# A two-layer graph kernel: order of the layer-norm steps at the first and last row chunk, the accumulator of one chunk, and the last chunk in halves

### What does this kernel compute?

```python
h = jnp.maximum(_layernorm(x, axis=-1), 0.0)
x = x + (h @ W[:, :128].T + (adj @ h) @ W[:, 128:].T + b)          # first layer
h = jnp.maximum(_layernorm(x, axis=-1), 0.0)
g = jax.nn.relu(jnp.matmul(adj, jnp.matmul(h, W1)) + b1)           # second layer
g = jax.nn.relu(jnp.matmul(adj, jnp.matmul(g, W2)) + b2)
return x + g
```

### Which lines change?

Five things, all in the order of the steps. First chunk: `apply_weights(0)` comes two slabs earlier on TensorE, the sum with the base and the statistics of its rows come inside chunk 0's last block instead of at its end and in the next chunk, and ScalarE's deviation and normalisation in chunk 2 come four and three slabs earlier; the last self term is made three slabs earlier. Last chunk: `apply_weights`, output, statistics, variance, deviation and shift come one to four slabs earlier, and the normalisation is spread over five slabs instead of four. Chunk 8 (`ON_SIDE`, the second sweep's first) accumulates onto what stands in `side_acc`, so that the side sum of chunk 7 isn't stored and added back, and ScalarE instead of VectorE copies the sum. In the last chunk the matmuls of the last three slabs run first for columns 0 to 511 and then for 512 to 1023, with a semaphore between. The last output half is finished and stored in two pieces of 256 columns, and the step before it on VectorE comes one slab later.

```diff
+ON_SIDE = CHUNKS
-LATE_STATS = {7: range(0, 3), 9: range(3, 6), 10: range(6, SLABS)}
+LATE_STATS = {5: range(0, 3), 6: range(3, 6), 7: range(6, SLABS)}
+LATE_NORM = {11: range(0, 2), 12: range(2, 4), 13: range(4, 5), 14: range(5, 6), 15: range(6, SLABS)}
+BY_HALVES = 3
+LAST_PIECES = [slice(0, R // 2)], [slice(R // 2, R * 3 // 4), slice(R * 3 // 4, R)]
...
         def side_chunks(c):
-            return sum(1 for _, _, runs in chunks[:c] if has_side(runs))
+            return sum(1 for k, (_, _, runs) in enumerate(chunks[:c]) if has_side(runs) and k != ON_SIDE - 1)
... ScalarE
-                nc.scalar.activation(s_buf[:], lead_acc[:, c % 2], ACT.Copy).then_inc(sum_ready, 1)
+                acc = side_acc[:] if c == ON_SIDE else lead_acc[:, c % 2]
+                nc.scalar.activation(s_buf[:], acc, ACT.Copy).then_inc(sum_ready, 1)
...
-                if has_side(runs):
+                if has_side(runs) and c != ON_SIDE - 1:
...
-                    if u == 14:
+                    if u == (14 if b < CHUNKS - 1 else 12):
                         save_self(b)
...
                     if c == 2:
-                        if slab == 5:
+                        if slab == 1:
                             deviation(ln1_unit(0), range(SLABS))
-                        if 7 <= slab <= 14:
-                            norm_x1(0, range(slab - 7, slab - 6))
+                        if 4 <= slab <= 11:
+                            norm_x1(0, range(slab - 4, slab - 3))
...
-                        if late == 11:
+                        if late == 9:
                             deviation(ln1_unit(c), range(SLABS))
-                        if 12 <= late <= 15:
-                            norm_x1(c, range(2 * late - 24, 2 * late - 22))
+                        if late in LATE_NORM:
+                            norm_x1(c, LATE_NORM[late])
                 else:
+                    if c == ON_SIDE + 1 and slab == 3:
+                        save_sum(ON_SIDE)
... VectorE
-                dve.wait_ge(slab_used, SLABS * lead_ends[c])
+                if c == final and some == cols(0):
+                    dve.wait_ge(first_half_summed, 1)
+                else:
+                    dve.wait_ge(slab_used, SLABS * lead_ends[c])
...
-                    if slab == PAIR * CHUNKS - 1:
+                    at = slab - SLABS * lead_ends[0]
+                    if at == 5:
                         first_output(0)
+                    if at in LATE_STATS:
+                        x1_stats(0, LATE_STATS[at])
+                    if at == 7:
+                        variance(ln1_unit(0), range(SLABS))
                 elif c < CHUNKS:
                     if c == 2:
-                        if slab == 1:
-                            x1_stats(0, HALF_CHUNK[0])
                         if slab == 2:
-                            x1_stats(0, HALF_CHUNK[1])
-                            variance(ln1_unit(0), range(SLABS))
-                        if slab == 6:
                             row_shift(ln1_unit(0), range(SLABS))
...
-                        if late == 6:
+                        if late == 5:
                             first_output(c)
...
-                        if late == 10:
+                        if late == 7:
                             variance(ln1_unit(c), range(SLABS))
-                        if late == 11:
+                        if late == 9:
                             row_shift(ln1_unit(c), range(SLABS))
                 elif c > CHUNKS:
-                    if slab == 2 and not ends_with_extra(c - 1):
+                    if slab == 2 and not ends_with_extra(c - 1) and c - 1 != ON_SIDE:
                         finish_sum(c - 1)
...
-                    if slab == 6 and c > 2 * CHUNKS:
+                    if slab == (7 if c == final else 6) and c > 2 * CHUNKS:
                         relu_plus_x1(c - 1).then_inc(out_ready, 1)
...
-                relu_plus_x1(final, cols(half), half).then_inc(last_out_ready, 1)
+                for piece in LAST_PIECES[half]:
+                    relu_plus_x1(final, piece, half).then_inc(last_out_ready, 1)
... TensorE
-                if c == 0:
+                if c == ON_SIDE:
+                    accs = [(LEAD[1], side_acc[:], False)]
+                elif c == 0:
...
+            def last_slabs(blk, acc, g):
+                for half in range(HALVES):
+                    for u in range(SLABS - BY_HALVES, SLABS):
+                        if half == 0:
+                            pe.wait_ge(rest_ready, blk.n * SLABS + (u + 1))
+                        for w, a in ((g_high, a_high), (g_high, a_rest), (g_rest, a_high)):
+                            mm = nc.tensor.matmul(acc[:, cols(half)], w[:, g, u], a[:, u % DEPTH, cols(half)],
+                                                  start=False, stop=False, skip_group_check=True)
+                        if half == 1:
+                            mm.then_inc(slab_used, 1)
+                    if half == 0:
+                        mm.then_inc(first_half_summed, 1)
...
-                    if u == 10:
+                    if u == (10 if b < CHUNKS - 1 else 7):
                         self_term(b)
-                    if slab == SLABS * lead_ends[0] + 3:
+                    if slab == SLABS * lead_ends[0] + 1:
                         apply_weights(0)
...
-                    if c == CHUNKS - 1 and slab == late_slab + 2:
+                    if c == CHUNKS - 1 and slab == late_slab + 1:
                         apply_weights(c)
```

More of the change, by code:

```diff
@@ L241, in build @@
         slab_used = sem("slab_used")
+        first_half_summed = sem("first_half_summed")
         first_slab_loaded = sem("first_slab_loaded")
@@ L363, in _ @@
                 run_chunk(sp, c, load_block)
-            for half in range(HALVES):
-                sp.wait_ge(last_out_ready, half + 1)
-                sp.dma_start(out_rows[chunks[final][1], :, cols(half)], o_buf[:, final % 2, cols(half)]
+            pieces = [*LAST_PIECES[0], *LAST_PIECES[1]]
+            for k, piece in enumerate(pieces):
+                sp.wait_ge(last_out_ready, k + 1)
+                sp.dma_start(out_rows[chunks[final][1], :, piece], o_buf[:, final % 2, piece]
                              ).then_inc(last_out_stored, 16)
-            sp.wait_ge(last_out_stored, 16 * HALVES)
+            sp.wait_ge(last_out_stored, 16 * len(pieces))
         @block.gpsimd
@@ L845, in product_block @@
                 for u in range(SLABS):
+                    if c == final and u >= SLABS - BY_HALVES:
+                        continue
                     pe.wait_ge(rest_ready, blk.n * SLABS + (u + 1))
@@ L856, in product_block @@
                         steps_after(c, blk.slab + u)
+                if c == final:
+                    last_slabs(blk, lead_acc[:, c % 2], LEAD[sweep])
+            def last_slabs(blk, acc, g):
[10 more added lines that the diff above has]
+                        mm.then_inc(first_half_summed, 1)
             def steps_after(c, slab):
```

### Where does the old version spend its time?

How to read it: one execution, slowest core, us unless ns; L and a number is a source line. 1 busy time by engine, 2 the same in 40 slices (tenths; PEclk the granted TensorE clock), 3 DMA queues, 4 the chain that set the end, 5 groups by cost and what they waited for, 6 DMA issues and landing times.

```text
span 2181.1 us, 27281 instructions
## 1 busy us (share of the span) xinstructions
PE 2166.1 (99%) x9820; PEld 1797.2 (82%) x9820; DVE 1664.4 (76%) x1744; ACT 1418.0 (65%) x1552; POOL 18.4 (1%) x40
## 2 busy tenths in 40 slices
PE   8999999999999999999999999999999999999999
PEld 7888888888888888888788888888888888888887
DVE  8998878786775765866778686777786777777798
ACT  8898776675665654755766565666675666656675
POOL 0000000000000000000000000000000000000000
PEclk9999999999999999999999999999999999999999
DMA  9998887686765665766877676777676767778795
GB/s 367 367 355 337 306 309 290 250 305 253 265 252 217 243 228 192 270 239 215 300 273 297 233 293 234 271 264 270 256 294 254 270 249 290 268 269 309 293 354 205
DMA packets 84978, 600.32 MB, mean 275 GB/s; under 512 B 9440, under 2 KB 9440, under 8 KB 13856
## 3 DMA queue, kind: packets, MB, share of 16 engines
q1 hardware_dynamic: 80208, 579.90, 71.5%
q0 software_dynamic: 4688, 19.34, 2.4%
HBM read 590.81 MB, written 8.39 MB: 275 GB/s over the span
## 4 chain that ended last, share of the span: by engine, by line
PE 94%; DVE 3%; ACT 2%; DMA 1%; issue 0%; SPq 0%; ACTq 0%
PE lead_acc L850 51%; PE side_acc L850 27%; PE work_ps L850 14%; DVE a_rest L619 2%; PE work_ps L796 2%; ACT a_high L460 1%; DMA a_ring<-in_adj_t 1%; PE side_acc L796 1%; DVE g_rest L623 0%; ACT h_all L418 0%; PE work_ps L789 0%; DVE stats L562 0%; DVE mean_var L571 0%; DVE o_buf L655 0%; ACT h_all L488 0%
## 5 line engine op out<-in xcount | busy, mean ns | idle before, releaser
L619 DVE TENSOR_TENSOR a_rest<-a_ring,a_high 128x1024 fp32r<-128x1024 f32 x1104 | 1326.9, 1222 | 493.2 <-ACT a_high L460 481.5
L460 ACT ACTIVATE a_high<-a_ring 128x1024 fp32r<-128x1024 f32 x1104 | 1160.6, 1057 | 718.7 <-PE side_acc L850 596.6
L850 PE MATMUL lead_acc<-a_high,g_high 128*128 128x512 f32 x1760 | 547.0, 392 | 4.2 <-DVE g_rest L623 3.7
L850 PE MATMUL lead_acc<-a_rest,g_high 128*128 128x512 f32 x1760 | 542.2, 389 | 0.0
L850 PE MATMUL lead_acc<-a_high,g_rest 128*128 128x512 f32 x1760 | 542.0, 389 | 0.0
L850 PEld LDWEIGHTS lead_acc<-a_high,g_high 128*128 128x128 f32 x1760 | 326.4, 188 | 74.5 <-issue 3.8
L850 PEld LDWEIGHTS lead_acc<-a_high,g_rest 128*128 128x128 f32 x1760 | 330.4, 188 | 69.1
L850 PEld LDWEIGHTS lead_acc<-a_rest,g_high 128*128 128x128 f32 x1760 | 330.4, 188 | 69.0
L850 PE MATMUL side_acc<-a_high,g_high 128*128 128x512 f32 x880 | 271.5, 390 | 0.8 <-DVE g_rest L623 0.4
L850 PE MATMUL side_acc<-a_rest,g_high 128*128 128x512 f32 x880 | 271.0, 389 | 0.0
L850 PE MATMUL side_acc<-a_high,g_rest 128*128 128x512 f32 x880 | 271.0, 389 | 0.0
(11 more groups left out here) (50 smaller groups left out, 455.8 us busy)
## 6 DMA issues: line engine op xcount, KB each, us to landing
a_ring<-in_adj_t SPq DMA_DIRECT2D x551, 1024.0 KB, 4.9
x_rows<-x_buf POOLq DMA_DIRECT2D x8, 512.0 KB, 5.3
h_all<-in_adj_t POOLq DMA_DIRECT2D x4, 1024.0 KB, 5.8
part<-in_x_rows POOLq DMA_DIRECT2D x7, 512.0 KB, 8.0
out_rows<-o_buf POOLq DMA_DIRECT2D x7, 512.0 KB, 3.7
h_all<-x_rows POOLq DMA_DIRECT2D x6, 512.0 KB, 3.6
a_ring<-in_adj_t SPq DMA_DIRECT2D x2, 512.0 KB, 5.1
part<-in_x_rows SPq DMA_DIRECT2D x2, 256.0 KB, 2.8
```

What stands on the lines that cost most here:

```text
L460: nc.scalar.activation(a_high[:, u % DEPTH], slab_of(blk, u), ACT.Copy).then_inc(high_ready, 1)
L619: rest = nc.vector.tensor_tensor(a_rest[:, u % DEPTH], slab_of(blk, u), a_high[:, u % DEPTH].bitcast(F32), ALU.subtract)
L850: mm = nc.tensor.matmul(acc[:, cols(half)], w[:, g, u], a[:, u % DEPTH, cols(half)], start=opens and u == 0 and (w, a) == (g_high, a_high) ...
```

### What were the times without the change?

| what | value |
|---|---|
| median of 3 runs | 2183.35 us (2183.03 to 2184.97) |
| the profiled execution | 2182.88 us, span 2181.1 us |
| TensorE matmul busy | 2166.1 us (99%) |
| VectorE busy | 1664.4 us (76%) |
| ScalarE busy | 1418.0 us (65%) |
| granted TensorE clock | 1.00 of full |
| DMA | 600.32 MB, mean 275 GB/s |

### What happened to the run time?

The edit hardly moved the run time (-0.15%).

The changed kernel takes 2180.4 us (median of 22 runs, 2180.07 to 2182.37), the kernel before 2183.82 us (22 runs, 2183.03 to 2186.66). The ratio is 0.9985, with a 95% interval of 0.9979 to 0.9991: 3.4 us, or 0.15%. The profiled execution of the changed kernel took 2180.30 us with a span of 2178.5 us.

The account below looks back on a forecast made before the run. TensorE, busy for 99% of the span, was taken to bound the kernel, leaving short waits and the tail: 2.0 + 0.7 + 0.4 + 0.8 = 3.9 us, from 2183.35 to 2179.4 us, range 2177.8 to 2182.4 us.

Parts of the forecast that it names:

- What bounds it: Whole kernel: TensorE bounds it, busy for 99% of the span; only its short waits and the tail can be won.
- End of chunk 7: Between 1030 and 1045 us: about 2.5 us lost; earlier statistics and normalisation over five slabs bring 2.0 us back.
- Chunk 0: TensorE's stall between 205 and 240 us: moving the rows' work into the chunk's last block wins 0.7 us.
- From chunk 8 to chunk 9: Between 1045 and 1092 us: one VectorE addition less and one ScalarE copy in place of another, perhaps 0.4 us.
- Tail: Kernel's end: the sum's first half is added under the last nine matmuls, last step cut in two; 0.8 us earlier.
- The other side: Both chunks' stalls double as earlier work delays splits: 3.3 us more against 0.8 us, 2185.9 us; slower by over 0.2%: 0.04.

### Why was the prediction near in time, and where its steps missed?

Main cause of the outcome: the kernel got 3.4 us (0.15%) faster because TensorE, busy for 99% of the time before and after, waits less at two places: at the end of the first layer's last chunk, where the product with the weights, the output, the statistics and the normalisation come one to three slabs earlier (1.16 us by the traces; with these steps alone put back the kernel took 2182.27 us, only 1.7 us below the kernel before in the same series), and in the tail, where the last sum's first half is added under matmuls (0.98 us; with the tail alone put back, 2181.70 us, 2.3 us below the kernel before). By the traces the accumulator of chunk 8 gave 0.5 us and chunk 0's steps 0.3 us.

Forecast were 2179.4 us and 3.9 us of gain. The time came out at 2180.4 us, inside the range; "within 0.2%" was the likeliest of the three, at 0.56, and is what happened. But the forecast started from 2183.35 us, the median of three runs, where 22 runs give 2183.82 us. From its own starting point the measured gain is 2.95 us, not 3.9 us; the traces show 2.92 us. Two of its four terms were too large, by 1.3 us together, and the other two too small by 0.2 us.

- **What bounds it.** That only short waits and the tail could be won was right: 1062.6 us of the second and third sweep passed with a difference of 0.02 us.
- **End of chunk 7: 2.0 us forecast, 1.16 us measured.** This is the term that was most off. The forecast put the loss there at 2.5 us, from the number of matmuls between 1030 and 1045 us, and wanted 2.0 us of it back from earlier statistics and a normalisation spread over five slabs. Start to start 3.2 us were lost, as the largest stall lay on the edge of the window, at 1045.2 us. So the loss was put too low, and the share that comes back too high: 2.1 us remain. It was taken that work which comes earlier is hidden. It isn't all hidden: VectorE now does the output, the statistics and the variance in one run, with no pause over 0.05 us from 1023.5 to 1037.6 us. Part of it, in VectorE's timeline of the changed kernel:

```profile
1024.61 1.21 DVE L627 TENSOR_TENSOR x_buf<-work_ps,h_all 128x1024 f32<-128x1024 f32 x1
1025.86 0.68 DVE L577 BATCH_NORM_STATS2 stats<-x_buf 128x6 f32<-128x128 f32 x3
1026.45 1.21 DVE L634 TENSOR_TENSOR a_rest<-a_ring,a_high 128x1024 fp32r<-128x1024 f32 x1
1027.58 0.67 DVE L577 BATCH_NORM_STATS2 stats<-x_buf 128x6 f32<-128x128 f32 x3
1028.17 1.20 DVE L634 TENSOR_TENSOR a_rest<-a_ring,a_high 128x1024 fp32r<-128x1024 f32 x1
1029.29 0.48 DVE L577 BATCH_NORM_STATS2 stats<-x_buf 128x6 f32<-128x128 f32 x2
1029.80 0.64 DVE L586 BATCH_NORM_AGGREGATE mean_var<-stats 128x2 f32<-128x6 f32 x8
1030.37 1.19 DVE L634 TENSOR_TENSOR a_rest<-a_ring,a_high 128x1024 fp32r<-128x1024 f32 x1
1031.47 0.68 DVE L638 TENSOR_TENSOR g_rest<-h_all,g_high 128x512 fp32r<-128x512 f32 x1
```

The last line, g_rest, is the remainder of the features for the next block, and TensorE can't start that block without it. At its pace of 1.36 us a slab TensorE would have started it at 1031.25 us, 6.64 us behind the first of these lines. VectorE's own work up to g_rest, three splits and g_rest itself, takes 4.04 us, which leaves 2.6 us of slack. The output, the statistics and the variance take 3.5 us from start to start. So g_rest ends 0.9 us too late, at 1032.16 us, and TensorE starts at 1032.21 us. Then ScalarE waits 0.96 us for the shift and works without a pause from 1033.6 to 1045.4 us, which makes the second stall: at 1042.1 us VectorE waits 0.49 us for ScalarE's split, and the next g_rest, behind that, ends at 1043.97 us, just ahead of TensorE's start at 1044.11 us. With the variance alone put one slab later, the first stall fell to 0.30 us, but ScalarE began to normalise 0.48 us later, TensorE lost 0.5 us more in this stretch, and the kernel took 2181.34 us, 0.9 us more than with the whole change; with the normalisation back on four slabs the loss was 0.3 us. So the chain from the variance to the last normalised slice sets the time here, and the stall at 1032 us is the price of starting it early.
- **Chunk 0: 0.7 us forecast, 0.28 us measured.** This failed likewise: moving the work of chunk 0's rows into the chunk's last block was to win nearly the whole stall. The forecast counted the old stall as gone and no new one. TensorE's idle time between 205 and 240 us is 0.57 us where it was 0.55 us. The output, statistics and variance are again one run on VectorE, from 204.5 to 213.2 us. It began behind idle stretches of VectorE of 2.0 and 0.63 us, as ScalarE may split only four slabs ahead and had waited 1.25 us until TensorE had used one. TensorE stands idle for 0.57 us before g_rest of chunk 2's first block has come. With the first chunk's steps alone put back this stall vanished and the old ones returned, and the kernel took 2180.79 us.
- **From chunk 8 to chunk 9: 0.4 us forecast, 0.46 us measured.** One addition less on VectorE shortens the stall at the start of chunk 9's SHARED block, as reasoned. With chunk 8 alone back on its own accumulator, and the addition and copy with it, that stall was 0.96 us instead of 0.42, and the time 2180.99 us.
- **Tail: 0.8 us forecast, 0.98 us measured.** As reasoned, the addition of the sum's first half runs under the last matmuls, and the product with the weights starts right behind the last block matmul: TensorE's wait of 0.78 us is gone. The cut of the last output into two pieces, counted by the forecast with the rest, won nothing: from the first bias addition to the end it takes 5.3 us, where it took 5.2 us.
- **The other side.** The forecast named as the strongest way to a slower kernel that the earlier work delays the splits and doubles the stalls, where DMA is at its limit. New stalls came, twice, but each (0.82 and 1.09 us) was smaller than the ones it replaced (1.08 us, and 2.2 us of the 3.2). Late transfers are seen in some executions only (below).

With one part alone put back the gain over the kernel before was 1.7 us (last chunk's steps), 2.3 us (tail), 3.0 us (accumulator) and 3.2 us (first chunk's steps), where the whole change gains 3.4. The parts are thus worth 1.7, 1.15, 0.45 and 0.25 us, together 3.6 us, near the 3.4 us of the whole, so nothing points to parts that lean on each other. But each gain has an interval of about 2 us to either side, so that the medians alone prove neither this nor which part is largest; the sizes rest on the traces, one execution of each kernel. One thing stays open: the two traces account for 2.9 us from chunk 0's fifth slab on (2.6 us over the whole executions, as the changed one came 0.3 us later to that slab), and the medians give 3.4. The profiled execution of the kernel before was one of its fastest (2182.88 us beside a median of 2183.82); what its slower executions lose, and where, was not traced.

The Trainium skill, in Perfetto Trace Analysis, section Optimization Strategy, advises to find the gaps on the engine that matters, then what it waits for, and to make that start sooner or finish faster. This case's trace agrees and adds a number to the first way: at chunk 7 starting sooner took 3.2 us of loss down to 2.1 us, and 1.1 us of these are new.

### What carries over to other kernels?

Where two engines feed a third through a buffer of few slabs, work on a feeding engine may be moved earlier only as far as its slack allows. Look for the first item behind the moved work that the fed engine waits for, take the time until it is due, and subtract the feeder's own work up to it; what is left is the slack. Here it was 2.6 us, the moved work took 3.5 us, and the stall was about the difference. Start a long chain early even at the price of a smaller stall, but forecast that stall. Read losses from start to start between known matmuls, not from idle time in a window, check that a stall lies behind the step that was moved, and judge parts of some tenths of a microsecond by trace marks and not by medians.

### What did the runs show of the hardware that was not expected?

A wait costs TensorE more than its idle time in the profile: 0.80 us idle at 1032 us was 0.96 us from start to start, and the next pair came another 0.13 us late; 0.60 us was 0.77 and 0.09 us. The other stalls of these traces show about the same 0.15 us and 0.1 us on top. The 0.15 us is a matter of the record: a row of two matmuls is 0.62 us long, but the next row starts 0.45 us after it, so that the rows overlap by about 0.16 us when nothing stalls. The 0.1 us is a real delay of the matmul behind the first one: its start comes 0.34 us after that of the first (1032.21 and 1032.55 us), where 0.23 us is the pace.

The stretch of single blocks behind chunk 7 asks for about all that the transfers bring. From 1044 to 1062 us the kernel before moved 354 GB/s and the changed one 391 GB/s, with its DMA engines 92% and 98% busy. In the kernel before, in the changed one, with the tail put back, and in both kernels that shift the variance or the normalisation, ScalarE never waited for a slab to arrive there. In the other three it did, for 1.5, 1.2 and 1.7 us, and 3.1 us later TensorE stalled 0.5 to 0.7 us. Elsewhere the traces with the tail put back and with the variance later have such a wait too, of 1.0 us each, with a stall of about 0.5 us 3.6 us later. One of the three has the old long stalls of chunk 7, so that the change makes late transfers likelier isn't shown. ScalarE's line from the execution with the first chunk's steps put back, which took 2182.20 us where the median of that kernel is 2180.79 us, shows one:

```profile
1053.50 1.06 ACT L473 ACTIVATE a_high<-a_ring 128x1024 fp32r<-128x1024 f32 x1 [1.71 <-DMA a_ring<-in_adj_t]
```

The Trainium skill, in DMA: Bandwidth & Descriptors, section Bandwidth, puts the share of HBM bandwidth of one core at about 358 GB/s when both cores of a pair stream, and gives 425 GB/s for a 16 MB load with the neighbouring core idle. This trace, with one core at work, agrees: its 391 GB/s over 18 us lies above 358 and below 425.
